# The last stage of a Fourier-layer and whitening kernel: expansion of the conv spectrum in float32r on two row tiles, results 512 columns at a time

## The chip, the cores and the metric

The kernel runs on one core of one Trainium2 chip. The metric is the device time of one execution in microseconds (us). The engines are named as the profile names them: PE (TensorE, matrix products; PEld is its weight load), DVE (VectorE), ACT (ScalarE), POOL (GpSimd), SP (SyncE, which issues the DMA transfers of this stage).

## The reference

`x` has shape (16, 64, 256, 256) in float32, 256 MiB. Two residual layers follow one another:

```
x = x + conv(gn(x))       # layer 0: rfft2, 32 x 17 low modes times a complex weight per head, irfft2, bias
x = x + whiten(gn(x))     # layer 1: per group of 16, inverse Cholesky factor of the covariance times the centred data
```

`gn` is a group normalization over two channels and the whole image (32 groups). The whitening runs over groups of 16 image columns, with the statistics taken over all batches, channels and rows.

## The kernel before

Two channels that share a normalization group are a pair; there are 512 pairs (NP), 64 units of 16 channels (NU). The first stage reads all of `x` and makes the spectra and the Gram matrices. A middle part multiplies the modes by the weights and works out statistics, covariance and whitening matrix. The last stage, which starts at about 1811 us of the trace, reads `x` again and writes the output, 512 KB in and 512 KB out per pair.

In the last stage each pair takes these steps.

- **Expansion** (L593 to L598, `expand`): the conv part of the pair is held as a small spectrum `C` of 128 rows x 34 columns (rows: channel of the pair, parity, cosine or sine, mode along the image's rows). POOL writes it three times side by side into `cs` (L814), and PE multiplies `cs` (128 x 102, the stationary side) by a table `hb` (128 x 512, float32: zero outside each channel's own 256 columns) into a PSUM bank, bank 0 for even and bank 1 for odd pairs. The result `v`, 102 x 512, has three equal copies one below the other.
- **Split**: ACT copies the bank to `v_h`, rounded to float32r (`high`, L743); DVE subtracts it in the middle copy, so that `v_r` holds the high part, the low part and the high part again (`split`, L1038 to L1044).
- **Turn** (L600 to L612): for each half of the image's columns, four transposes of the loaded `x_re` (L607) go into bank 2 or 3, and one float32r product of `v_r` with the table `ey_r` (L611) adds the conv part to them. ACT copies the bank to `xt_sb` (L753).
- **Whitening** (L614 to L632): ACT scales the whitening matrix `whit` by the pair's normalization into `wr` (`scaled`), POOL adds the identity into `wp` (L825, 128 x 2 x 128), and PE multiplies the transposed data by `wp` in 32 float32 products on four 64 x 64 tiles (L627, each in two passes), channel 0 into banks 4 and 5, channel 1 into banks 6 and 7.
- **Result** (L1046 to L1058): DVE adds one and subtracts another correction in four steps of 128 x 256 into `o_sb`; SP stores it (L404).

Each engine has its own program of four pairs in a loop; the order in it is written by hand, and engines wait for one another by semaphores. `nth(name, n)` waits for the n-th event of a name, on top of a head start (`HEAD`), which stands for buffers that are free at the beginning. PE works in the order turn(q), expand two pairs ahead, whitened(q - 1). SP's queue takes, for each pair, the wait for `x_re_used`, the load four pairs ahead, the wait for `o_ready`, and the store. `x_re` and `o_sb` have four buffers each.

Of the kernel before, what the change touches and what calls it, by code (L numbers as in the profile page):

```python
# [23 lines left out]
P = 128  # L24
# [14 lines left out]
COLS = dict(cut_mid=1, cut_low=1, hc=2 * KH, ew=2 * BL, hb=2 * H, e0=W, e1=W, rot=P, fold=KW + 1, eye=P, eye32=2 * BL, dc=1, hk=1, hh=1,  # L39
# [11 lines left out]
def tables():  # L51
# [19 lines left out]
    by_parity = hk_row.reshape(P, H // 2, 2).transpose(0, 2, 1).reshape(P, H)  # L71
    hb = by_parity[:, None, :] * (chan[:, None] == np.arange(2))[:, :, None]
    put("hb", hb.reshape(P, 2 * H))
# [56 lines left out]
def whiten_kernel(nc, x, w_re, w_im, bias, table, out):  # L130
# [21 lines left out]
    with ctx:  # L152
# [75 lines left out]
        whit, msum, mwhit = sb("whit", [P, 2, P]), sb("msum", [P, 2, P]), sb("mwhit", [P, 2, W])  # L228

        with nc.sbuf_tensor("spectrum", [P, NP * KW], f32) as reg1:  # L230
# [3 lines left out]
        v_h, v_r = sb("v_h", [P, 2, 512], f32r), sb("v_r", [P, 2, 512], f32r)  # L234
        ey_h, ey_r = sb("ey_h", [P, W], f32r), sb("ey_r", [P, W], f32r)
        xt_sb = sb("xt_sb", [P, 2, 2, 512])
        wr, wp = sb("wr", [P, 2, 2, P]), sb("wp", [P, 2, 2, P])
        cs = sb("cs", [P, 4, 3, KW])
# [10 lines left out]
            cs_ready w_scaled w_ready x_re_in0 x_re_in1 x_re_in2 x_re_in3 v_mm ey_in ey_high ey_ready v_high v_split xt2_mm xt2_copied o_begun o_mm o_ready x_re_used0 x_re_used1 x_re_used2 x_re_used3  # L249
# [4 lines left out]
                    tensor=dict(xt_mm=4, dt_mm=1, q_half=2, q_mm=2, v_mm=4, xt2_mm=4, o_mm=4,  # L254
# [3 lines left out]
                    vector=dict(v_split=2, d_copied=1, diag_done=1, rot_read=1, q_read=2, o_ready=1),  # L258
                    gpsimd=dict(gram_used=2, w_ready=2))
# [14 lines left out]
        def _(sp):  # L274
# [102 lines left out]

            sp.wait_ge(*nth("cov_ready", 1))
# [19 lines left out]
            sp.wait_ge(*nth("ms_ready", 1))  # L398
            def load(t, j):
                sp.dma_start(x_re[:, 2 * j:2 * j + 2], x_rows[:, ds(t * 8 + 2 * j, 2)]).then_inc(S[f"x_re_in{j}"], 16)  # L400

# [5 lines left out]
            for j in range(4):  # L407
                load(0, j)
# [11 lines left out]
        def _(pe):  # L420
# [172 lines left out]
            def expand(t, q):  # L593

                pe.wait_ge(*nth("cs_ready", t * 4 + q + 1))
                pe.wait_ge(*nth("v_split", t * 4 + q - 1))
                mm(bank[q % 2][0:3 * KW, :], cs[:, q].rearrange("p a b -> p (a b)"), T("hb"),  # L597
                   **one).then_inc(S["v_mm"], 1)  # L598

            def turn(t, q):  # L600

                pe.wait_ge(*nth(f"x_re_in{q}", t * 16 + 16))
                for half in range(2):
                    pe.wait_ge(*nth("xt2_copied", t * 8 + 2 * q + half - 1))
                    for c in range(2):
                        for r in range(2):
                            mm(bank[2 + half][:, H * c + P * r:H * c + P * r + P],  # L607
                               x_re[:, 2 * q + c, r, P * half:P * half + P], T("eye"), start=c == 0 and r == 0,
                               stop=False, is_transpose=True, skip_group_check=True)
                    pe.wait_ge(*nth("v_split", t * 4 + q + 1))  # L610
                    mm(bank[2 + half][:, :], ey_r[0:3 * KW, P * half:P * half + P], v_r[0:3 * KW, q % 2],  # L611
                       start=False, stop=True, skip_group_check=True).then_inc(S["xt2_mm"], 1)  # L612

            def whitened(t, q):  # L614
                e = q % 2
                pe.wait_ge(*nth("w_ready", t * 4 + q + 1))
                pe.wait_ge(*nth("xt2_copied", t * 8 + 2 * q + 2))
                for c in range(2):
                    pe.wait_ge(*nth("o_ready", t * 8 + 2 * q + c - 1))
                    pe.sem_inc(S["o_begun"], 1)  # L620
                    for r in range(2):
                        for half in range(2):
                            for rows in range(2):
                                k = slice(KH * rows, KH * rows + KH)
                                for cols in range(2):
                                    h0, at = H * c + P * r + KH * cols, P * r + KH * half
# [3 lines left out]
                            if c == 0 and r == 0 and half == 0:  # L630
                                ins.then_inc(S[f"x_re_used{q}"], 1)
                    ins.then_inc(S["o_mm"], 1)  # L632

            def four(t, first=False, last=False):

                for q in range(4):
                    turn(t, q)
                    if q < 2:
                        expand(t, q + 2)
                    elif not last:  # L640
                        expand(t + 1, q - 2)
# [5 lines left out]
            pe.wait_ge(*nth("ey_ready", 1))  # L647
            expand(0, 0)
            expand(0, 1)
# [11 lines left out]
        def _(act):  # L661
# [74 lines left out]
            copy(mwhit[:, :, :], bank[4][:, 0:W].unsqueeze(1).to_broadcast([P, 2, W]),  # L736
                 scale=1.0 / ROWS).then_inc(S["mw_ready"], 1)
            def scaled(t, q):
                act.wait_ge(*nth("w_ready", t * 4 + q - 1))
                copy(wr[:, q % 2].rearrange("p a b -> p (a b)"), flat(whit[:, :, :]),  # L740
                     scale=r1[:, ds(t * 4 + q, 1)]).then_inc(S["w_scaled"], 1)

            def high(t, q):  # L743
                act.wait_ge(*nth("v_mm", t * 4 + q + 1))
                act.wait_ge(*nth("v_split", t * 4 + q - 1))
                copy(v_h[0:3 * KW, q % 2], bank[q % 2][0:3 * KW, :]).then_inc(S["v_high"], 1)

            def four(t, last=False):
                for q in range(4):
                    act.wait_ge(*nth("o_mm", t * 8 + 2 * q - 2))  # L750
# [3 lines left out]
                    if not (last and q == 3):  # L754
                        scaled(*((t, q + 1) if q < 3 else (t + 1, 0)))
                    if not (last and q >= 2):
                        n, m = (t, q + 2) if q < 2 else (t + 1, q - 2)
                        high(n, m)

            scaled(0, 0)  # L760
            for q in range(2):
                high(0, q)
# [5 lines left out]
        def _(pool):  # L768
# [41 lines left out]
            pool.wait_ge(*nth("ey_in", 16))  # L810
            nc.gpsimd.tensor_copy(ey_h[:, :], ey_f).then_inc(S["ey_high"], 1)
            def spectrum_of(t, q):
                pool.wait_ge(*nth("v_mm", t * 4 + q - 3))
                nc.gpsimd.tensor_copy(cs[:, q], C[:, ds(t * 4 + q, 1)].to_broadcast([P, 3, KW])  # L814
                                      ).then_inc(S["cs_ready"], 1)

            def four(t, last=False):
                for q in range(4):
                    if not (last and q >= 2):
                        spectrum_of(*((t, q + 2) if q < 2 else (t + 1, q - 2)))  # L820
# [279 lines left out]
```

## Time and profile before

| | us |
|---|---|
| Median of 3 runs | 3609.13 (3603.41 to 3613.36) |
| The profiled execution | 3615.33 |
| Its span | 3613.5 |
| PE busy | 3219.1 (89% of the span) |
| DVE busy | 1632.0 (45%) |
| ACT busy | 1616.6 (45%) |
| POOL busy | 647.1 (18%) |
| DMA | 1002.06 MB, mean 277 GB/s |

Busy time is the time in which at least one instruction of the engine is recorded. Products on PE are pipelined, so a record is longer than the time for which it keeps the next one away; the distance between two starts tells the latter. The span begins with the first and ends with the last recorded event. A weight load (PEld) runs beside products.

### The profile page before, as it was taken

How to read it: one execution, taken by the hardware profiler on the slowest of the kernel's cores; microseconds unless marked ns; L12 is line 12 of the kernel's file. 1: busy time of each engine (PE TensorE's matmuls, PEld its weight loads, DVE VectorE, ACT ScalarE, POOL GpSimd, SP SyncE). 2: the span in 40 equal slices, each digit the busy share in tenths (PEclk: the TensorE clock that was granted, in tenths of full speed). 3: DMA queues.
4: the chain of work that ended last, by engine and by line, in shares of the span. 5: the costliest groups of instructions: out<-in, count | busy, mean ns of one | idle time of the engine just before them, and what ended most of it. 6: DMA issues, size and time to landing. Idle time of an engine off the chain costs nothing.

```text
span 3613.5 us, 204588 instructions
## 1 busy us (share of the span) xinstructions
PE 3219.1 (89%) x84613; PEld 2208.9 (61%) x84613; DVE 1632.0 (45%) x3336; ACT 1616.6 (45%) x4008; POOL 647.1 (18%) x1178
## 2 busy tenths in 40 slices
PE   5999999999999744166499999999999999999999
PEld 3666666666666434022267777777777767777776
DVE  0111111111111322855556666666666666666666
ACT  1333333333333323000056666666666666666665
POOL 1000000000000010455322222222222222222222
PEclk7999999999999755599799999999999999999999
DMA  9999999999999684199588888888888888888888
GB/s 212 309 305 305 307 302 304 310 307 306 301 303 304 167 112 62 41 349 355 186 266 299 299 300 299 300 298 301 299 299 300 298 301 298 301 299 300 301 299 288
DMA packets 630398, 1002.06 MB, mean 277 GB/s; under 512 B 103728, under 2 KB 202176, under 8 KB 630336
## 3 DMA queue, kind: packets, MB, share of 16 engines
q1 hardware_dynamic: 602688, 917.23, 80.0%
q10 hardware_dynamic: 27648, 83.90, 8.4%
q8 instruction: 52, 0.85, 0.1%
q14 instruction: 10, 0.08, 0.0%
HBM read 639.69 MB, written 361.28 MB: 277 GB/s over the span
## 4 chain that ended last, share of the span: by engine, by line
PE 84%; issue 5%; DMA 5%; DVE 3%; POOL 2%; SPq 0%; POOLq 0%; ACT 0%; DVEq 0%; ACTq 0%
PE bank L627 15%; PE bank L607 15%; PE bank L448 15%; PE bank L597 12%; PE bank L440 10%; PE bank L611 7%; PE bank L457 5%; DMA reg<-gram_d 4%; PE bank L469 2%; PE bank L534 2%; POOL reg L805 1%; POOL reg L801 1%; DVE reg L952 1%; DVE tmp L946 1%; DMA reg<-in_x_dram 1%
## 5 line engine op out<-in xcount | busy, mean ns | idle before, releaser
L663 ACT ACTIVATE xt_sb<-bank 128x512 f32<-128x512 f32 x1024 | 611.4, 597 | 697.4 <-PE bank L611 658.3
L1052 DVE SCALAR_TENSOR_TENSOR o_sb<-bank,m,mwhit 128x256 f32<-128x256 f32 x2048 | 846.4, 476 | 1.7 <-PE bank L627 1.7
L627 PEld LDWEIGHTS bank<-wp,xt_sb 64*64 64x64 f32 x32768 | 524.6, 134 | 398.6 <-issue 398.5
L607 PE MATMUL bank<-tab,reg 128*128 128x128 f32 x4096 | 643.3, 279 | 20.7 <-issue 20.4
L1043 DVE SCALAR_TENSOR_TENSOR v_r<-v_h,tab,bank 102x512 fp32r<-102x512 f32 x512 | 382.7, 747 | 607.3 <-ACT v_h L663 606.8
L627 PE MATMUL bank<-wp,xt_sb 64*64 64x64 f32 x32768 | 595.0, 221 | 0.8 <-DVE o_sb L1052 0.8
L825 POOL TENSOR_TENSOR wp<-wr,tab 128x256 f32<-128x256 f32 x512 | 326.3, 637 | 1356.4 <-PE bank L627 1351.4
L448 PE MATMUL bank<-reg,tab 128*64 128x256 f32 x4096 | 565.6, 396 | 3.4 <-issue 3.3
L607 PEld LDWEIGHTS bank<-tab,reg 128*128 128x128 f32 x4096 | 469.3, 140 | 99.3 <-issue 38.6
L597 PE MATMUL bank<-tab,cs 128*102 128x512 f32 x1024 | 525.0, 594 | 1.9 <-DVE ey_r L1035 1.9
L663 ACT ACTIVATE xh<-bank 128x256 f32<-128x256 f32 x512 | 196.3, 383 | 734.5 <-PE bank L448 726.7
L611 PE MATMUL bank<-v_r,ey_r 102*128 102x512 f32 x1024 | 488.6, 477 | 0.0
L440 PE MATMUL bank<-reg 128*32 128x32 f32 x32768 | 405.1, 199 | 38.5 <-DMA reg<-in_x_dram 20.6
L440 PEld LDWEIGHTS bank<-reg 128*32 128x32 f32 x32768 | 358.3, 110 | 106.0 <-issue 96.0
L663 ACT ACTIVATE reg<-bank 128x256 f32<-128x256 f32 (+4 forms) x800 | 290.8, 366 | 162.5 <-PE bank L534 122.1
L448 PEld LDWEIGHTS bank<-reg,tab 128*64 128x64 f32 x4096 | 252.8, 137 | 101.4 <-issue 8.3
L663 ACT ACTIVATE v_h<-bank 102x512 fp32r<-102x512 f32 x512 | 305.7, 597 | 3.6 <-PE bank L597 3.6
L865 DVE TENSOR_TENSOR gmask<-gram,tab 128x512 f32<-128x512 f32 x64 | 44.3, 692 | 480.2 <-ACT gram L663 480.2
L663 ACT ACTIVATE wr<-whit,ssq 128x256 f32<-128x256 f32 x512 | 255.4, 499 | 0.0
L558 PE MATMUL bank<-reg 128*64 128x290 f32 x1024 | 156.6, 429 | 93.4 <-DMA reg<-xh_d 80.5
L457 PE MATMUL bank<-tab,xh 128*128 128x128 f32 x1024 | 225.7, 302 | 0.3 <-ACT xh L663 0.3
L457 PEld LDWEIGHTS bank<-tab,xh 128*128 128x128 f32 x1024 | 103.1, 141 | 200.0 <-issue 200.0
(122 smaller groups left out, 1771.8 us busy)
## 6 DMA issues: line engine op xcount, KB each, us to landing
reg<-in_x_dram SPq DMA_DIRECT2D x256, 1024.0 KB, 8.5
reg<-in_x_dram SPq DMA_DIRECT2D x512, 512.0 KB, 3.9
out_dram<-o_sb SPq DMA_DIRECT2D x512, 512.0 KB, 3.0
xh_d<-xh ACTq DMA_DIRECT2D x128, 512.0 KB
reg<-xh_d SPq DMA_DIRECT2D x128, 512.0 KB, 5.9
gram_d<-gram ACTq DMA_DIRECT2D x64, 256.0 KB
reg<-gram_d SPq DMA_DIRECT2D x64, 256.0 KB, 4.8
spec_d<-psu SPq DMA_DIRECT2D x512, 8.5 KB
```

Of the source, the lines that this page charges most:

```text
L440: ins = mm(bank[q // 4][BL * j:BL * j + BL, at:at + BL], blk, blk, start=q % 4 == 0 and c == 0 and t == 0 and half == 0, stop=c == 1 and t ...
L448: ins = mm(bank[2 + q % 2][KH * c:KH * c + KH, 0:W], hc[:, t], x_in[:, 2 * q + c, t], start=t == 0, stop=t == 1, skip_group_check=True)
L457: ins = mm(bank[4 + q % 2][:, P * half:P * half + P], xh[:, q, P * half:P * half + P], T("eye"), start=half == 0, stop=True, is_transpose= ...
L558: ins = mm(bank[2 + e][KH * c:KH * c + KH, 0:W + KW], cr[:, e, q], crs[:, e, q], start=q < 2, stop=q >= PAIRS - 2)
L597: mm(bank[q % 2][0:3 * KW, :], cs[:, q].rearrange("p a b -> p (a b)"), T("hb"), **one).then_inc(S["v_mm"], 1)
L607: mm(bank[2 + half][:, H * c + P * r:H * c + P * r + P], x_re[:, 2 * q + c, r, P * half:P * half + P], T("eye"), start=c == 0 and r == 0, ...
L611: mm(bank[2 + half][:, :], ey_r[0:3 * KW, P * half:P * half + P], v_r[0:3 * KW, q % 2], start=False, stop=True, skip_group_check=True).the ...
L627: ins = mm(bank[4 + 2 * c + rows][KH * cols:KH * cols + KH, at:at + KH], xt_sb[k, e, half, h0:h0 + KH], wp[k, e, half, KH * rows:KH * rows ...
L663: copy = lambda o, i, **k: nc.scalar.activation(o, i, ACT.Copy, **k)
L825: nc.gpsimd.tensor_tensor(out=wp[:, e], in0=wr[:, e], in1=T("eye").unsqueeze(1).to_broadcast([P, 2, P]), op=ALU.add).then_inc(S["w_ready"], 1)
L1043: v.scalar_tensor_tensor(out=v_r[r3, e], in0=v_h[r3, e], scalar=T("cut_mid", 3 * KW), in1=bank[e][r3, :], op0=ALU.mult, op1=ALU.add).then_ ...
L1052: ins = v.scalar_tensor_tensor(out=by_rows(o_sb[:, q, 2 * c:2 * c + 2])[:, rows], in0=bank[4 + 2 * c + rows][:, 0:W].rearrange("p (g w) -> ...
```

## The change

The change is in the last stage, with a few preparations ahead of it.

- **Expansion**: `expand(m, e)` does two pairs at once. The spectrum is split by POOL into a high and a low part (`cs_h`, `cs_l`, both float32r, L818 and L821), the table into `hk_h` and `hk_l` (once, by ACT and DVE). Three float32r products are added up: high by high, low by high, high by low. Each channel takes its own 64 rows (a row tile) and its own bank: channel 0 bank 0, channel 1 bank 1, with 256 columns per pair. These are 12 products of 102 x 256 per two pairs. The table `hb` with its zeros goes. Both banks are used anew by every call.
- **Split**: for two pairs at once, one channel at a time, and on DVE it now comes behind the result and the mixing of the same step.
- **Whitening matrix**: `scaled` on ACT and the addition on POOL become one DVE instruction per pair (`mixed`, L1040), 128 x 2 x 64, from `whit64`, which holds only the diagonal 64 x 64 blocks.
- **Whitening**: the same 32 products; a pair now fills two banks with both channels (4 and 5, or 6 and 7), so consecutive pairs use different banks, and one event (`o_mm`) per pair follows the last product.
- **Result**: two DVE steps of 128 x 512 instead of four of 128 x 256.
- **Loads**: `x_re_used` follows the last transpose of the turn; the first four loads are issued once the loop over units has read its last data, ahead of the store of the covariance.

The core of the diff:

```diff
-            def expand(t, q):
-                pe.wait_ge(*nth("cs_ready", t * 4 + q + 1))
-                pe.wait_ge(*nth("v_split", t * 4 + q - 1))
-                mm(bank[q % 2][0:3 * KW, :], cs[:, q].rearrange("p a b -> p (a b)"), T("hb"),
-                   **one).then_inc(S["v_mm"], 1)
+            def expand(m, e):
+                pe.wait_ge(*nth("cs_ready", m + 1))
+                pe.wait_ge(*nth("v_split", m * 2))
+                for q in range(2):
+                    for i, (a, b) in enumerate(((cs_h, hk_h), (cs_l, hk_h), (cs_h, hk_l))):
+                        for c in range(2):
+                            k = slice(KH * c, KH * c + KH)
+                            ins = mm(bank[c][0:3 * KW, W * q:W * q + W], a[k, e, q].rearrange("p a b -> p (a b)"),
+                                     b[k, :], start=i == 0, stop=i == 2, skip_group_check=True)
+                ins.then_inc(S["v_mm"], 1)
...
+                    if half == 1:
+                        ins.then_inc(S[f"x_re_used{q}"], 1)
-                    pe.wait_ge(*nth("v_split", t * 4 + q + 1))
+                    pe.wait_ge(*nth("v_split", t * 4 + 2 * (q // 2) + 2))
...
-                                    ins = mm(bank[4 + 2 * c + rows][KH * cols:KH * cols + KH, at:at + KH],
-                                             xt_sb[k, e, half, h0:h0 + KH], wp[k, e, half, KH * rows:KH * rows + KH],
-                                             start=r == 0 and half == 0, stop=True, skip_group_check=True)
+                                    ins = mm(bank[4 + 2 * e + rows][KH * cols:KH * cols + KH, at:at + KH],
+                                             xt_sb[k, e, half, h0:h0 + KH], wp[k, e, half],
+                                             start=c == 0 and r == 0 and half == 0, stop=True, skip_group_check=True)
...
+            def mixed(t, q):
+                dve.wait_ge(*nth("o_mm", t * 4 + q - 1))
+                v.scalar_tensor_tensor(out=wp[:, q % 2], in0=whit64[:, :, :], scalar=r1[:, ds(t * 4 + q, 1)],
+                                       in1=T("eye64").unsqueeze(1).to_broadcast([P, 2, KH]),
+                                       op0=ALU.mult, op1=ALU.add).then_inc(S["w_ready"], 1)
```

The order of PE's instructions in the loop. Each row is a line of the kernel, its operation, what it writes and reads, and the shape of the output. Ahead of the change, one pair:

```order
L607 MATMUL bank2<-tab,reg3 128x128 x4
L610 REGISTER_ALU
L611 MATMUL bank2<-v_r,ey_r 128x512
L604 REGISTER_ALU
L607 MATMUL bank3<-tab,reg3 128x128 x4
L611 MATMUL bank3<-v_r,ey_r 128x512
L597 MATMUL bank1<-tab,cs 102x512
L627 MATMUL bank4<-wp,xt_sb 64x64 x2
L627 MATMUL bank5<-wp,xt_sb 64x64 x2
```

With the change, from the second half of a pair's turn (L614 are the transposes, L620 the product with `ey_r`) into the expansion, whose second half is the same six rows again, followed by the whitening L637:

```order
L614 MATMUL bank3<-tab,reg3 128x128 x4
L620 MATMUL bank3<-v_r,ey_r 128x512
L597 REGISTER_ALU
L598 ISA
L603 MATMUL bank0<-hk_h,cs_h 102x256
L603 MATMUL bank1<-hk_h,cs_h 102x256
L603 MATMUL bank0<-hk_h,cs_l 102x256
L603 MATMUL bank1<-hk_h,cs_l 102x256
L603 MATMUL bank0<-hk_l,cs_h 102x256
L603 MATMUL bank1<-hk_l,cs_h 102x256
```

One wide float32 product for each pair has become twelve narrow float32r products behind every second one, alternating between banks 0 and 1.

The order of DVE's instructions in the loop. Ahead of the change, L1043 is the split and L1052 the result:

```order
L1043 SCALAR_TENSOR_TENSOR v_r<-v_h,tab,bank1 102x512
L1047 ISA
L1049 ISA
L1052 ISA
L1052 SCALAR_TENSOR_TENSOR o_sb<-bank4,m0,mwhit 128x4x64
L1052 SCALAR_TENSOR_TENSOR o_sb<-bank5,m0,mwhit 128x4x64
L1049 REGISTER_ALU
L1052 SCALAR_TENSOR_TENSOR o_sb<-bank6,m0,mwhit 128x4x64
L1052 SCALAR_TENSOR_TENSOR o_sb<-bank7,m0,mwhit 128x4x64
```

With the change, the even step: L1060 is the result of the pair before, L1040 the mixing, L1049 the split:

```order
L1060 SCALAR_TENSOR_TENSOR o_sb<-bank6,m0,mwhit 128x8x64
L1060 SCALAR_TENSOR_TENSOR o_sb<-bank7,m0,mwhit 128x8x64
L1039 ISA
L1040 ISA
L1040 SCALAR_TENSOR_TENSOR wp<-whit64,ssq,tab 128x128
L1046 ISA
L1048 ISA
L1049 SCALAR_TENSOR_TENSOR v_r<-v_h,tab,bank0 102x512
L1048 REGISTER_ALU
L1049 SCALAR_TENSOR_TENSOR v_r<-v_h,tab,bank1 102x512
```

The split has moved from the head of a step to its end, behind the two results and the mixing.

## Rows read from the trace of the kernel before

**Rows 1.** The page: busy shares (part 1) and the chain that ended last (part 4).

```profile
PE 3219.1 (89%) x84613; PEld 2208.9 (61%) x84613; DVE 1632.0 (45%) x3336; ACT 1616.6 (45%) x4008; POOL 647.1 (18%) x1178
...
PE 84%; issue 5%; DMA 5%; DVE 3%; POOL 2%; SPq 0%; POOLq 0%; ACT 0%; DVEq 0%; ACTq 0%
PE bank L627 15%; PE bank L607 15%; PE bank L448 15%; PE bank L597 12%; PE bank L440 10%; PE bank L611 7%; PE bank L457 5%; DMA reg<-gram_d 4%; PE bank L469 2%; PE bank L534 2%; POOL reg L805 1%; POOL reg L801 1%; DVE reg L952 1%; DVE tmp L946 1%; DMA reg<-in_x_dram 1%
```

**Rows 2.** Groups by line, 1850 to 3600 us: line, engine, shapes, count | busy us, mean ns | idle.

```profile
L607 PE MATMUL bank<-tab,reg 128*128 128x128 f32 x4000 | 628.4, 279 | 20.5 <-issue 20.4
...
L627 PE MATMUL bank<-wp,xt_sb 64*64 64x64 f32 x32000 | 580.7, 221 | 0.0
...
L597 PE MATMUL bank<-tab,cs 128*102 128x512 f32 x1000 | 511.5, 592 | 0.0
L611 PE MATMUL bank<-v_r,ey_r 102*128 102x512 f32 x1000 | 477.2, 477 | 0.0
...
L825 POOL TENSOR_TENSOR wp<-wr,tab 128x256 f32<-128x256 f32 x500 | 318.7, 637 | 1325.9 <-PE bank L627 1325.9
...
L663 ACT ACTIVATE wr<-whit,ssq 128x256 f32<-128x256 f32 x500 | 249.4, 499 | 0.0
```

**Rows 3.** Timeline of PE: start us, us, what, count; one pair, then a loop's end.

```profile
2505.83 0.66 PE L607 MATMUL bank<-tab,reg 128*128 128x128 f32 x4
2506.24 0.47 PE L611 MATMUL bank<-v_r,ey_r 102*128 102x512 f32 x1
2506.55 0.60 PE L607 MATMUL bank<-tab,reg 128*128 128x128 f32 x4
2506.91 0.48 PE L611 MATMUL bank<-v_r,ey_r 102*128 102x512 f32 x1
2507.23 1.02 PE L597 MATMUL bank<-tab,cs 128*102 128x512 f32 x2
2508.18 1.16 PE L627 MATMUL bank<-wp,xt_sb 64*64 64x64 f32 x64
2509.27 0.66 PE L607 MATMUL bank<-tab,reg 128*128 128x128 f32 x4
...
2515.06 1.16 PE L627 MATMUL bank<-wp,xt_sb 64*64 64x64 f32 x64
2516.39 0.65 PE L607 MATMUL bank<-tab,reg 128*128 128x128 f32 x4 [0.17 <-issue]
```

**Rows 4.** Timeline of PE in the last pairs of the stage.

```profile
3601.56 0.66 PE L607 MATMUL bank<-tab,reg 128*128 128x128 f32 x4
...
3602.64 0.48 PE L611 MATMUL bank<-v_r,ey_r 102*128 102x512 f32 x1
3603.05 1.33 PE L627 MATMUL bank<-wp,xt_sb 64*64 64x64 f32 x64
...
3607.78 1.36 PE L627 MATMUL bank<-wp,xt_sb 64*64 64x64 f32 x64 [0.81 <-DVE o_sb L1052]
```

**Rows 5.** Timeline of DVE beside the pair of rows 3: the split, then four results.

```profile
2505.67 0.75 DVE L1043 SCALAR_TENSOR_TENSOR v_r<-v_h,tab,bank 102x512 fp32r<-102x512 f32 x1 [1.38 <-ACT v_h L663]
2506.34 1.65 DVE L1052 SCALAR_TENSOR_TENSOR o_sb<-bank,m,mwhit 128x256 f32<-128x256 f32 x4
```

**Rows 6.** Timeline of all engines ahead of the last stage, for hand-overs and DVE widths.

```profile
1741.91 1.20 PE L558 MATMUL bank<-reg 128*64 128x290 f32 x8 [0.22 <-DMA reg<-xh_d]
...
1743.16 0.46 DVE L980 TENSOR_TENSOR reg<-bank,reg 128x290 f32<-128x290 f32 x1 [0.96 <-PE bank L558]
...
1745.23 0.44 DVE L973 TENSOR_TENSOR reg<-reg,ssq_part 128x272 f32 x1
...
1769.01 0.28 DVE L1001 TENSOR_SCALAR rows<-reg 1x256 f32<-1x256 f32 x1
1769.40 0.17 PEld L575 LDWEIGHTS bank<-tab,reg 35*32 35x32 f32 x2 [1.36 <-DVEq L1002]
...
1774.76 0.23 DVE L1010 SCALAR_TENSOR_TENSOR cov<-tab,cov 128x64 f32<-128x64 f32 x1
```

**Rows 7.** Stretches: length, busy us of PE, PEld, DVE, ACT, POOL, clock, DMA share, GB/s.

```profile
2502.00:2505.00 3.00, 2.83 (x44) 1.79 (x39) 2.29 (x5) 1.62 (x4) 0.85 (x2) 1.00 1.01 341
2505.50:2508.40 2.90, 2.90 (x52) 1.92 (x48) 2.32 (x5) 1.59 (x5) 0.85 (x2) 1.00 1.01 338
...
1812.00:1816.00 4.00, 2.10 (x5) 0.99 (x5) 0.58 (x1) 0.99 (x2) 2.04 (x6) 0.50 1.05 396
2000.00:3500.00 1500.00, 1482.28 (x32582) 1055.12 (x32584) 991.93 (x2141) 914.36 (x1715) 363.55 (x856) 1.00 0.89 299
200.00:1100.00 900.00, 896.57 (x31007) 604.88 (x31007) 103.79 (x198) 349.01 (x1382) 0.00 (x0) 1.00 1.00 305
1570.00:1740.00 170.00, 110.17 (x736) 46.63 (x736) 99.42 (x184) 0.00 (x0) 98.22 (x93) 1.00 1.08 355
```

More of the change, by code:

```diff
@@ L753, in four @@
                         copy(xt_sb[:, q % 2, half], bank[2 + half][:, :]).then_inc(S["xt2_copied"], 1)
[L754 to L762, printed above, removed]
+                    if q == 0:
+                        high(t * 2 + 1)
+                    elif q == 2 and not last:
+                        high(t * 2 + 2)
+            act.wait_ge(*nth("ey_in", 16))
+            copy(ey_h[:, :], ey_f).then_inc(S["ey_high"], 1)
+            copy(hk_h[:, :], T("hk_rows")).then_inc(S["hk_high"], 1)
+            high(0)
             with act.Fori(0, NP // 4 - 1) as t:
@@ new lines, in split @@
+            def split(m, e):
+                dve.wait_ge(*nth("xt2_mm", m * 4 - 4))
+                for c in range(2):
+                    dve.wait_ge(*nth("v_high", m * 2 + c + 1))
+                    v.scalar_tensor_tensor(out=v_r[r3, e, c].rearrange("p a b -> p (a b)"),
+                                           in0=v_h[r3, c].rearrange("p a b -> p (a b)"),
+                                           scalar=T("cut_mid", 3 * KW), in1=bank[c][r3, :],
+                                           op0=ALU.mult, op1=ALU.add).then_inc(S["v_split"], 1)
@@ new lines, in result @@
+                for rows in range(2):
+                    part = lambda a: a.rearrange("p (n k w) -> p k n w", k=2, w=KH)[:, rows]
+                    v.scalar_tensor_tensor(
+                        out=part(o_sb[:, q].rearrange("p a w -> p (a w)")),
+                        in0=bank[4 + 2 * e + rows][:, :].rearrange("p (n w) -> p n w", w=KH),
+                        scalar=m1[:, ds(t * 4 + q, 1)],
+                        in1=part(mwhit[:, :, :].rearrange("p a w -> p (a w)")),
+                        op0=ALU.add, op1=ALU.subtract).then_inc(S["o_ready"], 1)
@@ L1060, in four @@
             def four(t, first=False, last=False):
                 for q in range(4):
-                    if not (last and q >= 2):
-                        split(*((t, q + 2) if q < 2 else (t + 1, q - 2)))
                     if q >= 1:
@@ L1067, in four @@
                         result(t - 1, 3)
+                    if not (last and q == 3):
+                        mixed(*((t, q + 1) if q < 3 else (t + 1, 0)))
+                    if q == 0:
+                        split(t * 2 + 1, 1)
+                    elif q == 2 and not last:
+                        split(t * 2 + 2, 0)
+            mixed(0, 0)
             split(0, 0)
-            split(0, 1)
             four(0, first=True)
```

140 lines of the change are left out of this document (59 added, 81 removed).

## Prediction

> **What bounds the kernel now.** I read the page first: its busy shares and the chain that ended last [rows 1]. TensorE (PE) is busy for 89% of the span and carries 84% of the chain; three of the chain's four longest entries (L627, L607, L597), and L611 behind them, are lines of the last stage, the only one that the change touches, apart from a few setup steps. Then the groups by line between 1850 and 3600 us [rows 2]: 1000 products L597 are 500 channel pairs, so a pair takes 1750 / 500 = 3.50 us, and all 512 pairs 1792 us. PE's idle time there is 20 us. Then the timeline of PE [rows 3], where the reader should take differences of start times, since records overlap. One pair: four transposes (2505.83 to 2506.24, 0.41 us), L611 (0.31), four transposes (0.36), L611 (0.32), expansion L597 in two passes (2507.23 to 2508.18, 0.95), whitening L627 (1.09). Sum 3.44; at the loop's end L627 to L607 takes 1.33 instead of 1.09, 0.24 more once in four pairs, which makes 3.50. The granted clock from 2000 to 3500 us is 1.00 [rows 7]. DMA is the next thing to look at: its share is 0.89 at 299 GB/s [rows 7].
>
> **Part 1, the expansion (removed 0.95 us per pair on the path).** It becomes twelve float32r products of 256 columns per two pairs. No row shows such a product on 64 rows. Upper bound: L611, float32r with 512 columns, holds PE for 0.31 to 0.32 us [rows 3], so 256 columns cost at most 0.155. Lower: the last transpose starts at 2506.55 + 0.60 - 0.27 = 2506.88, 0.03 us ahead of L611, and needs its own pitch of (0.60 - 0.27) / 3 = 0.11 first, which leaves L611 0.23 for 512 columns, 0.11 for 256. I take 0.11, since in these rows the transposes' part is plainly inside L611's record. Do two row tiles run together? L627 uses four 64x64 tiles: 64 records in 1.09 us are 17 ns each, far under the 218 ns of one record [rows 2, 3], and its tiles include two row halves. So I count six steps of 0.11 = 0.66 us. Going from L611 to 64-row tiles costs 0.09: at the stage's end, where no expansion follows, L611 to L627 is 0.41 us (3602.64 to 3603.05) against 0.32 to L597 [rows 4]. E = 0.75 us per two pairs, against 1.90: 1.15 saved if nothing else ends later. Bounds of E: 0.66 (no switch) to 12 x 0.155 + 0.09 = 1.95 (one after the other).
>
> The Trainium skill states in TensorEngine Tiling (Array Packing), Key Properties, that changing the tiling mode drains TensorE. The 0.09 us between the two followers of L611 agrees with a small drain; by the page the sum would hold one such price more per two pairs, and by the rows it does.
>
> **Part 2, what PE then waits for.** PE's own work for two pairs: transposes and L611 up to the expansion 1.40, E 0.75, L627 1.09, the second pair 1.49 to its L627 [rows 4] and 1.09 again: 5.82, with half of the loop's 0.24 5.94, or 2.97 us per pair. But VectorE (DVE) now issues, in the even step, the two results of the pair before, the mixing of a whitening matrix, and only then both splits, and the next even pair's first L611 needs both splits. Before, the split stood first. The chain from the end of PE's L627 slot: the last product ends 0.07 later (2508.18 + 1.16 against 2509.27) [rows 3]; PE to DVE 0.05 (1741.91 + 1.20 to 1743.16) [rows 6]; two results of 512 columns at the pitch of a 512-column step, 2505.67 to 2506.34 = 0.67 each [rows 5]; the mixing of 128 columns, between 0.23 (64 columns) and 0.44 (272) [rows 6], taken as 0.30 less 0.07 of overlap: 0.23; splits 0.67 and 0.75 [rows 5]; DVE to PE 0.11 (1769.01 + 0.28 to 1769.40) [rows 6]. Sum 0.07 + 0.05 + 1.34 + 0.23 + 1.42 + 0.11 = 3.22. PE reaches that L611 on its own after 1.49 + 1.09 + 0.41 = 2.99, or 3.23 across the loop's end. So PE waits 0.23 us at half of the even pairs, and the loop's cost goes under it. From that L611 on: 0.99 to the expansion, E, 1.09. The cycle is 3.22 + 0.99 + 0.75 + 1.09 = 6.05, 3.03 us per pair.
>
> The Trainium skill, TensorEngine Tiling (Array Packing), PSUM Bottleneck, says that tiling speeds TensorE but not the evacuation of PSUM, which may become the bottleneck. By busy time the rows say no: that work alone would allow 2.3 us per pair on DVE. By its place in the order they say yes, with the 0.23 us above.
>
> **Part 3, what lies beside.** ScalarE: six copies of 0.60 per two pairs, 3.6 of 6.05 us, since the scaling (0.50 per pair) goes; both v_h copies end before DVE gets to the splits. DVE: four results and two splits at 0.67 and two mixings, 4.5 us. GpSimd: two operations of 204 columns per two pairs, each at most the 0.64 of its 256-column step [rows 2], one cycle ahead. If one of these ran late by x, the cycle would grow by x; none is within 1 us. Each pair's load is now released after the last transpose instead of inside L627, so SP issues it directly behind a store; its four buffers give it some 9 us. The first four loads, moved ahead of the covariance store, pass SP before cov_d is ready and are landed before it: nothing. Start and end: the copy of mwhit is twice as wide (+0.5 us), two copies and a subtraction come ahead of the first expansion, the wide results end 0.4 later, and a wait of 0.81 on o_sb in the last pairs goes [rows 4]: about +1 us in all.
>
> **Part 4, DMA.** A pair moves 2 x 0.524 = 1.049 MB. At 3.03 us that asks for 346 GB/s. Over two bursts with a share of 1.01 the engines moved 341 and 338 GB/s [rows 7]: 3.08 and 3.10 us per pair. Bounds: reads alone ran at 396 GB/s, and at 355 in the loop before (2.65 and 2.95 us); the first stage, mixed and at share 1.00, ran at 305 (3.44). I take 338, since those rows are the same transfers. So my forecast is that DMA ends last by a hair, at **3.10 us per pair**: 512 x 3.10 = 1587 us.
>
> **The sum.** The profiled execution took 3615.3 us (span 3613.5). 3615.3 - 1792 + 1587 + 1 = 3411; the median of the runs, 3609.1, stands 0.17% below that execution, so 3405.
>
> **The rivals.** (a) DMA gives no floor, as queued stores and loads overlap better than the bursts do: the DVE chain sets 3.03 (1551 us, 3369), or, if its terms are 0.2 too long, PE does with 2.97 (1521 us, 3339). For: the 396 of reads. Against: the dip when a store hands over to a load is inside the bursts. (b) DMA is worse than the bursts when it never rests: at 305 GB/s 3.44 us, 1761 us, 3579. Against: that stage also moves pieces under 512 B. (c) The change doesn't do what it says, since float32r on 64 rows runs one tile at a time: E = 12 x 0.11 + 0.09 = 1.41, cycle 6.71, 1718 us, 3536. (d) **Slower**: one at a time, and each as long as half of L611's full hold, 0.155: E = 1.95, cycle 7.25, 1856 us, 3674. It decides from E = 7.00 - 5.30 = 1.70, 0.134 us per product. For it: no row has this form. Against: L627's tiles.
>
> **How the numbers follow.** Forecast (3.07 to 3.20 us per pair) 0.46; (a) 0.28; (b) 0.12; (c) 0.09; (d) 0.04; no change 0.01. A measurement here can tell about 0.3% from no change. Cases faster by more: all but (d) and a tail of (b): 0.94; same 0.02; slower 0.04. The range runs from PE's own bound, 3330 with a little of E's switch gone, to (c), 3540; most of (b), (d) and the ends of (a) and (c) are left out, under 2 in 10.
>
> **What would show it.** In the changed kernel's groups the idle time ahead of the transposes should be put down to loads (DMA, reg from in_x), with a DMA share over 0.97 and 335 to 345 GB/s; if (a), the idle time stands ahead of L620 with DVE v_r behind it, some 30 us or more in 256 cycles. The twelve expansion products should start in pairs, the group taking 0.7 to 0.8 us up to L637; 1.4 or more is (c), 1.9 (d). The result steps should last 0.75 us each. I am wrong if PE's idle time stays under 20 us while the stage takes over 3.2 us per pair, or if a copy on ScalarE is what PE waits for.

## The result, and the profile after

The changed kernel takes **3447.43 us** (median of 4 runs, 3440.18 to 3449.89) against 3608.82 (median of 4, 3603.41 to 3613.36): a ratio of 0.955, interval 0.953 to 0.957. The profiled execution took 3449.89 us, its span is 3448.1. The forecast was 3405, the range 3330 to 3540: the time lies in the range, 42 us above the forecast.

The page of the changed kernel, busy shares and chain, to be read beside [rows 1]:

```profile
PE 3045.5 (88%) x86661; PEld 2265.0 (66%) x86661; DVE 1615.9 (47%) x2827; ACT 1414.5 (41%) x3498; POOL 454.7 (13%) x665
...
PE 72%; DVE 11%; issue 7%; DMA 7%; SPq 2%; DVEq 1%; ACT 0%; POOL 0%; ACTq 0%; POOLq 0%
PE bank L450 15%; PE bank L637 12%; PE bank L442 10%; PE bank L614 9%; PE bank L603 7%; PE bank L620 7%; DMA reg<-xh_d 5%; PE bank L459 5%; DVE v_r L1049 5%; PE bank L471 2%; PE bank L536 2%; PE bank L560 1%; DVE wp L1040 1%; SPq L307 1%; DVE o_sb L1060 1%
```

PE is still busy for 88% of the span, but its share of the chain has fallen from 84% to 72%, and DVE's has risen from 3% to 11%; `DVE v_r L1049`, the split, was not among the entries of before and has 5% of the span. L603 is the expansion (7% of the chain, against 12% for L597).

The groups by line, 1850 to 3430 us (line, engine, shapes, count | busy us, mean ns | idle), to be read beside [rows 2]:

```profile
L1060 DVE SCALAR_TENSOR_TENSOR o_sb<-bank,m,mwhit 128x512 f32<-128x512 f32 x995 | 699.9, 745 | 447.2 <-PE bank L637 447.2
L614 PE MATMUL bank<-tab,reg 128*128 128x128 f32 x3976 | 624.3, 279 | 16.9 <-issue 0.2
...
L637 PE MATMUL bank<-wp,xt_sb 64*64 64x64 f32 x31808 | 577.2, 221 | 0.0
...
L620 PE MATMUL bank<-v_r,ey_r 102*128 102x512 f32 x994 | 481.3, 484 | 6.5
...
L603 PE MATMUL bank<-hk_h,cs_h 64*102 64x256 f32 x992 | 160.3, 320 | 0.0
```

31808 records L637, 64 to a pair, are 497 pairs, so a pair takes 1580 / 497 = 3.18 us, against 3.50. For 512 pairs that is 1628 us against 1792. A result step of 512 columns lasts 745 ns. The idle column says little here: 6.5 us ahead of L620 in 1580 us. It counts only time in which no record of PE runs at all.

So the timeline of PE, two pairs and then a loop's end (start us, us, what, count), to be read beside [rows 3]:

```profile
2502.38 0.36 PE L603 MATMUL bank<-hk_h,cs_h 64*102 64x256 f32 x2
2502.58 0.28 PE L603 MATMUL bank<-hk_h,cs_l 64*102 64x256 f32 x2
...
2503.05 0.28 PE L603 MATMUL bank<-hk_l,cs_h 64*102 64x256 f32 x2
2503.26 1.16 PE L637 MATMUL bank<-wp,xt_sb 64*64 64x64 f32 x64
2504.35 0.66 PE L614 MATMUL bank<-tab,reg 128*128 128x128 f32 x4
...
2505.84 1.16 PE L637 MATMUL bank<-wp,xt_sb 64*64 64x64 f32 x64
2506.94 0.66 PE L614 MATMUL bank<-tab,reg 128*128 128x128 f32 x4
2507.65 0.50 PE L620 MATMUL bank<-v_r,ey_r 102*128 102x512 f32 x1
2507.99 0.60 PE L614 MATMUL bank<-tab,reg 128*128 128x128 f32 x4
2508.34 0.48 PE L620 MATMUL bank<-v_r,ey_r 102*128 102x512 f32 x1
2508.75 0.36 PE L603 MATMUL bank<-hk_h,cs_h 64*102 64x256 f32 x2
...
2509.63 1.16 PE L637 MATMUL bank<-wp,xt_sb 64*64 64x64 f32 x64
...
2512.22 1.16 PE L637 MATMUL bank<-wp,xt_sb 64*64 64x64 f32 x64
2513.52 0.65 PE L614 MATMUL bank<-tab,reg 128*128 128x128 f32 x4
2513.99 0.50 PE L620 MATMUL bank<-v_r,ey_r 102*128 102x512 f32 x1
```

From expansion to expansion (2502.38 to 2508.75) two pairs take 6.37 us. Again the differences of starts tell more than the records. Within the pair at 2506.94, the first L620 starts 0.71 us behind its transposes, where it took 0.41 before. In a row of records that overlap, no idle time appears, and still 0.30 us are lost. At the loop's end (2513.52 to 2513.99) it is 0.47, since there PE itself comes later.

DVE in the same stretch, to be read beside [rows 5]: the two results of a pair, the mixing, both splits, then the next results.

```profile
2504.61 1.41 DVE L1060 SCALAR_TENSOR_TENSOR o_sb<-bank,m,mwhit 128x512 f32<-128x512 f32 x2 [1.81 <-PE bank L637]
2505.93 0.34 DVE L1040 SCALAR_TENSOR_TENSOR wp<-whit,ssq,tab 128x128 f32<-128x128 f32 x1
2506.19 1.40 DVE L1049 SCALAR_TENSOR_TENSOR v_r<-v_h,tab,bank 102x512 fp32r<-102x512 f32 x2
2507.51 1.41 DVE L1060 SCALAR_TENSOR_TENSOR o_sb<-bank,m,mwhit 128x512 f32<-128x512 f32 x2
```

The splits end at 2506.19 + 1.40 = 2507.59, and L620 starts at 2507.65. That is the wait. In the next cycle, which holds the loop's end, the splits end at 2513.94 (2512.54 + 1.40) and L620 starts at 2513.99. The waits of all engines from 2000 to 3400 us, those of PE (who waited <- for whom: us in total, times, longest):

```profile
PEld bank L620 <- DVE v_r L1049: 31.9, 110, 0.3
PEld bank L614 <- issue: 29.4, 110, 0.3
```

PE's weight load waits for the split, 110 times in 220 cycles: once in each loop of four pairs, at the even pair inside it. No wait of PE for a load is listed. The stretch from 2000 to 3400 us (columns as in [rows 7]) and the transfers (KB each, median us to landing):

```profile
2000.00:3400.00 1400.00, 1379.31 (x35210) 1136.43 (x35212) 1004.68 (x1762) 764.89 (x1321) 208.52 (x440) 1.00 0.96 330
```

```profile
reg<-in_x_dram SPq DMA_DIRECT2D x512, 512.0 KB, 4.9
out_dram<-o_sb SPq DMA_DIRECT2D x512, 512.0 KB, 4.0
```

DMA moves 330 GB/s at a share of 0.96, and a load is landed 4.9 us after its issue.

### The profile page after: what moved, and what is told of

It reads as the page before. It is cut to its first block, busy times and chain, and to the rows that moved or that the text cites. A ratio compares the mean times of both kernels' runs of the same rounds, so it can differ in the third digit from the quotient of the medians.

```text
span 3448.1 us, 204857 instructions
## 1 busy us (share of the span) xinstructions
PE 3045.5 (88%) x86661; PEld 2265.0 (66%) x86661; DVE 1615.9 (47%) x2827; ACT 1414.5 (41%) x3498; POOL 454.7 (13%) x665
## 4 chain that ended last, share of the span: by engine, by line
PE 72%; DVE 11%; issue 7%; DMA 7%; SPq 2%; DVEq 1%; ACT 0%; POOL 0%; ACTq 0%; POOLq 0%
PE bank L450 15%; PE bank L637 12%; PE bank L442 10%; PE bank L614 9%; PE bank L603 7%; PE bank L620 7%; DMA reg<-xh_d 5%; PE bank L459 5%; DVE v_r L1049 5%; PE bank L471 2%; PE bank L536 2%; PE bank L560 1%; DVE wp L1040 1%; SPq L307 1%; DVE o_sb L1060 1%
## 5 line engine op out<-in xcount | busy, mean ns | idle before, releaser
L1060 DVE SCALAR_TENSOR_TENSOR o_sb<-bank,m,mwhit 128x512 f32<-128x512 f32 x1024 | 720.1, 745 | 460.3 <-PE bank L637 460.3
L614 PE MATMUL bank<-tab,reg 128*128 128x128 f32 x4096 | 644.6, 279 | 17.0 <-issue 0.2
L637 PE MATMUL bank<-wp,xt_sb 64*64 64x64 f32 x32768 | 595.2, 221 | 0.7 <-issue 0.6
L637 PEld LDWEIGHTS bank<-wp,xt_sb 64*64 64x64 f32 x32768 | 524.8, 134 | 104.0 <-issue 103.8
L614 PEld LDWEIGHTS bank<-tab,reg 128*128 128x128 f32 x4096 | 471.2, 140 | 96.3 <-issue 34.1
L620 PE MATMUL bank<-v_r,ey_r 102*128 102x512 f32 x1024 | 496.6, 485 | 7.8 <-DVE v_r L1049 1.2
L1049 DVE SCALAR_TENSOR_TENSOR v_r<-v_h,tab,bank 102x512 fp32r<-102x512 f32 x512 | 358.4, 742 | 6.1 <-ACT v_h L671 6.1
L671 ACT ACTIVATE v_h<-bank 102x512 fp32r<-102x512 f32 x512 | 277.5, 594 | 102.1 <-PE bank L603 102.1
L818 POOL CAST cs_h<-reg 128x204 fp32r x256 | 90.6, 354 | 1371.0 <-PE bank L603 1324.1
L620 PEld LDWEIGHTS bank<-v_r,ey_r 102*128 102x128 f32 x1024 | 193.5, 189 | 46.7 <-DVE v_r L1049 38.9
L560 PEld LDWEIGHTS bank<-reg 128*64 128x64 f32 x1024 | 67.0, 139 | 183.9 <-DMA reg<-xh_d 94.8
```

The costliest lines, as they stand in the source:

```text
L560: ins = mm(bank[2 + e][KH * c:KH * c + KH, 0:W + KW], cr[:, e, q], crs[:, e, q], start=q < 2, stop=q >= PAIRS - 2)
L614: ins = mm(bank[2 + half][:, H * c + P * r:H * c + P * r + P], x_re[:, 2 * q + c, r, P * half:P * half + P], T("eye"), start=c == 0 and r ...
L620: mm(bank[2 + half][:, :].rearrange("p (c h) -> p c h", c=2), ey_r[0:3 * KW, P * half:P * half + P], v_r[0:3 * KW, q // 2, :, q % 2], star ...
L637: ins = mm(bank[4 + 2 * e + rows][KH * cols:KH * cols + KH, at:at + KH], xt_sb[k, e, half, h0:h0 + KH], wp[k, e, half], start=c == 0 and r ...
L671: copy = lambda o, i, **k: nc.scalar.activation(o, i, ACT.Copy, **k)
L818: nc.gpsimd.tensor_copy(cs_h[:, e], three).then_inc(S["cs_high"], 1)
```

## The experiments

Kernels were measured on more than one chip, and the kernel before differs between them by up to 0.5% (3608.8 to 3626.4 us). So ratios to the kernel before on the same chip are compared; 0.001 of a ratio is 3.6 us. Where a kernel ran only once, the ratio has no interval.

### What the expansion costs, and why

**All products on one row tile.**

```diff
-                            k = slice(KH * c, KH * c + KH)
+                            k = slice(0, KH)
```

> In the changed kernel both channels' products read the same 64 rows, so that all twelve lie on one row tile; the second channel's expansion is then wrong, the rest is as before. If the two tiles run at the same time in the changed kernel, six more steps of about 0.117 us follow one another here: 0.70 us per two pairs, 179 us more than the changed kernel. If they took turns anyway, or if something else ends last, the time is the changed kernel's.

Measured: 3631.71 us against 3617.43, one run, a ratio of 1.004, about 176 us above the change. PE's expansion (each row is two products, channel 0 and 1):

```profile
2503.67 0.48 PE L603 MATMUL bank<-hk_h,cs_h 64*102 64x256 f32 x2
2503.99 0.39 PE L603 MATMUL bank<-hk_h,cs_l 64*102 64x256 f32 x2
2504.23 0.39 PE L603 MATMUL bank<-hk_l,cs_h 64*102 64x256 f32 x2
...
2505.25 1.16 PE L637 MATMUL bank<-wp,xt_sb 64*64 64x64 f32 x64
```

Two products take 0.235 us here and 0.117 in the change (2502.58 to 2503.05 in four steps). The whole expansion takes 1.58 us instead of 0.88. So in the change the two row tiles do run at the same time. Without that this change, as it stands, would have gained nothing. The sizes agree: from expansion to expansion a cycle is 7.05 us here, and (7.05 - 6.37) x 256 = 174 us.

**One float32 product in place of three float32r ones, on the same two tiles.**

```diff
-                    for i, (a, b) in enumerate(((cs_h, hk_h), (cs_l, hk_h), (cs_h, hk_l))):
+                    for i, (a, b) in enumerate(((cs_f, T("hk_rows")),)):
```

> The changed kernel with one float32 product per pair and channel instead of three float32r products, still on two row tiles and two banks (GpSimd copies the spectrum instead of taking a difference). It tells what float32r itself brings from what the row tiles and the lost zeros bring. The expansion before, 512 columns in float32, held PE for 0.95 us, so 256 columns are taken as 0.475. Theory tiles (most of the saving comes from the two row tiles at the same time, float32r brings little): 2 steps of 0.475 and about 0.1 for the change of tiles, 1.05 us against the 0.88 measured, so 0.17 more in each of 256 cycles, 44 us, a ratio of about 0.967. Theory float32r (float32 products do not run on two row tiles at the same time): 4 x 0.475 + 0.1 = 2.0 us, 1.1 more in each cycle, 287 us, a ratio of about 1.035. If the ratio is 0.955, the three float32r products bring nothing over one float32 product.

Measured: 3493.33 us against 3619.14, a ratio of 0.9653, interval 0.9634 to 0.9672, 37 us above the change. PE's expansion of two pairs and the whitening behind it (two records for each product):

```profile
2506.11 1.11 PE L604 MATMUL bank<-tab,cs_f 64*102 64x256 f32 x8
2507.15 1.16 PE L638 MATMUL bank<-wp,xt_sb 64*64 64x64 f32 x64
```

The expansion takes 1.04 us. Before the change it took 1.90 for two pairs. So 0.86 of the 1.02 us that the change takes off it come from the two row tiles and the lost zeros, and 0.16 from float32r (0.16 x 256 = 41 us, near the 37 measured). One float32 product takes (1.04 - 0.18) / 2 = 0.43 us, if the group's first and last step take 0.18 beyond the others here as they do in the change, which was not measured apart; three float32r products take 3 x 0.117 = 0.35 us, that is about 0.8 of it. The Trainium skill says in FP8 and Floating Point Precision, TensorE Precision Notes, that true float32 takes four passes through the array. An estimate from that, with one pass taken for a float32r product, is 0.75; the trace is near it, though it shows two records for each float32 product.

### What sets the pace of a pair

**Four result steps of 256 columns, the width of before.**

```diff
-                    v.scalar_tensor_tensor(
-                        out=part(o_sb[:, q].rearrange("p a w -> p (a w)")),
...
+                    for c in range(2):
+                        h = slice(4 * c, 4 * c + 4)
+                        ins = v.scalar_tensor_tensor(
+                            out=part(o_sb[:, q].rearrange("p a w -> p (a w)"))[:, h],
```

> In the changed kernel the result is written in four steps of 128 x 256 again, in the same place. Four at 0.39 us instead of two at 0.66: 0.24 us more in front of the splits. Theory O: the chain from TensorE's last whitening product to the next L620 grows by that, 61 us, about 3509 us. Theory D, or VectorE off the path: no change, about 3448 us.

Measured: 3531.04 us against 3626.4, a ratio of 0.9742, interval 0.9719 to 0.9765, 69 us above the change. Waits of PE, 2000 to 3300 us:

```profile
PEld bank L620 <- DVE v_r L1049: 83.9, 197, 0.5
...
PE bank L620 <- DVE v_r L1049: 29.6, 98, 0.3
```

The wait for the split is now there in all 197 cycles, and longer. A cycle takes 6.63 us instead of 6.37, 0.26 x 256 = 67 us. DVE's work between the whitening and the split goes into the time one to one: in the change, DVE's order sets the pace.

**The split at the head of DVE's step.**

```diff
             def four(t, first=False, last=False):
                 for q in range(4):
+                    if q == 0:
+                        split(t * 2 + 1, 1)
+                    elif q == 2 and not last:
+                        split(t * 2 + 2, 0)
                     if q >= 1:
                         result(t, q - 1)
...
-                    if q == 0:
-                        split(t * 2 + 1, 1)
-                    elif q == 2 and not last:
-                        split(t * 2 + 2, 0)
```

> In the changed kernel the two splits move back to the head of their step on VectorE, ahead of the result and the mixing; nothing else. The changed kernel's profiled execution shows 6.36 us per two pairs. Theory O (the order on VectorE makes TensorE wait, DMA has room left): TensorE's own work of 1.40 + 0.88 + 1.09 + 1.49 + 1.09 and half of the loop's 0.21 is left, 6.05 us per two pairs, 0.31 x 256 = 79 us less, about 3369 us. Theory D (DMA ends last): at the 330 GB/s of the changed kernel nothing changes, about 3448 us; at the 338 of the bursts 3.10 us per pair, about 3406 us, with TensorE waiting for loads.

Measured: 3466.25 us against 3626.4, a ratio of 0.9559, interval 0.9543 to 0.9575. No gain: the ratio is the change's own, as theory D has it for 330 GB/s (3448 us beside the change's 3447), and far from theory O (3369). Whether theory D's reason, DMA's rate, is the right one is tested further below. The wait for the split is gone, and another has come (2000 to 3300 us):

```profile
PEld bank L614 <- issue: 71.0, 157, 1.2
...
PE bank L614 <- DMA reg<-in_x_dram: 43.8, 109, 1.0
```

Where it comes from is read in three engines. DVE does the splits as soon as they can be had, and the results behind them:

```profile
2502.38 1.41 DVE L1049 SCALAR_TENSOR_TENSOR v_r<-v_h,tab,bank 102x512 fp32r<-102x512 f32 x2 [1.54 <-ACT v_h L671]
2503.70 1.40 DVE L1060 SCALAR_TENSOR_TENSOR o_sb<-bank,m,mwhit 128x512 f32<-128x512 f32 x2
```

SP stores these results, and only then issues the load that stands behind that store in its queue:

```profile
2505.27 0.38 SPq L408 DMA_DIRECT2D out_dram<-o_sb  x1
2506.18 0.38 SPq L380 DMA_DIRECT2D reg<-in_x_dram  x1
```

And PE waits for it until 2512.20, six microseconds later. The first row is the second half of the turn that set the buffer free, the second the start of the turn that waits:

```profile
2499.89 0.60 PE L614 MATMUL bank<-tab,reg 128*128 128x128 f32 x4
...
2512.20 0.65 PE L614 MATMUL bank<-tab,reg 128*128 128x128 f32 x4 [0.45 <-DMA reg<-in_x_dram]
```

The buffer of this load was free once the last transpose of its pair had ended (2499.89 + 0.60 = 2500.49). The load was issued 5.7 us later, at 2506.18, and its pair is the fourth one on, which starts at 2512.20; loads take 6.0 us to land here (median). The results, moved behind the splits, hold up the stores, and the stores hold up the loads.

### Is DMA the floor?

**The split first, and the loads one place earlier in SP's queue.** Each load now stands ahead of the store that it stood behind.

```diff
+            def loads_and_stores(t, first=False):
                 for j in range(4):
                     sp.wait_ge(*nth(f"x_re_used{j}", t))
                     load(t, j)
-                    store(t - 1, j)
+                    if j >= 1:
+                        store(t - 1, j - 1)
+                    elif not first:
+                        store(t - 2, 3)
```

> Splits at the head of the step as in the first kernel, and SP issues each load one place earlier: load j of a round stands ahead of the store of pair j - 1 of the round before, not behind it. The first kernel waited for loads at 330 GB/s although the kernel with one product reached 343. Theory L (the loads come late because they stand behind a store that waits for its result): DMA gets to 343 GB/s, 3.06 us per pair instead of 3.18, 61 us less than the first kernel, ratio to before about 0.939. Theory F (330 is what DMA gives beside this work): the first kernel's ratio, 0.956, with waits for loads as there.

Measured: 3411.49 us against 3617.43, a ratio of **0.943**, interval 0.9413 to 0.9448, 43 us under the change. The stretch from 2000 to 3300 us, and the starts of two expansions (the first row of each; L611 is the expansion here):

```profile
2000.00:3300.00 1300.00, 1282.77 (x33729) 1081.85 (x33722) 980.23 (x1686) 732.76 (x1265) 200.97 (x422) 1.00 1.00 340
```

```profile
2501.88 0.36 PE L611 MATMUL bank<-hk_h,cs_h 64*102 64x256 f32 x2
...
2507.94 0.37 PE L611 MATMUL bank<-hk_h,cs_h 64*102 64x256 f32 x2
```

6.06 us per two pairs, with 0.2 more at every loop's end, which makes 3.08 us per pair. The waits of PE in this stretch list neither a split nor a load; what is left of PE itself is the loop's end:

```profile
PE bank L622 <- issue: 17.2, 105, 0.2
```

So PE's own work ends last here, at 3.08 us per pair. That is why the ratio is 0.943 and not theory L's 0.939 (3.06) or the 3369 us of theory O above: the latter's 6.05 us per two pairs left out 0.09 between the last L620 and the expansion.

**The loads one place earlier, the split where the change has it.** The same edit of SP's queue alone.

> The changed kernel with SP's loads one place earlier and VectorE's order left as it is. In the changed kernel TensorE waited for the splits and for no load, so by theory O (the splits set its pace) and by theory L nothing changes: ratio to before 0.955. If it gets faster, loads were late in the changed kernel too.

Measured: 3457.43 us against 3617.43, a ratio of 0.9551, interval 0.9525 to 0.9578: the time of the change, with its wait (2000 to 3300 us; L628 is the product with `ey_r` here):

```profile
PEld bank L628 <- DVE v_r L1057: 29.6, 102, 0.3
```

The loads were not what it waited for.

**The split first, and the stores from ScalarE's queue.** SP issues loads only.

```diff
                     load(t, j)
-                    store(t - 1, j)
...
+            def stored(t, j):
+                act.wait_ge(*nth("o_ready", t * 8 + 2 * j + 2))
+                act.dma_start(out_rows[:, ds(t * 8 + 2 * j, 2)],
+                              o_sb[:, j].rearrange("p (c r) w -> p c r w", c=2)).then_inc(S[f"out_stored{j}"], 16)
```

> Splits at the head of the step, and the stores are issued by ScalarE on its own queue two steps behind, so that SP's queue holds loads alone and issues each as soon as its buffer is free. Theory L: 3.03 to 3.06 us per pair, ratio 0.935 to 0.939. Theory F: 0.956. If two queues mix reads and writes finer and that costs DMA, as in the first stage (305 GB/s, 3.44 us per pair): about 0.99.

Measured: 3406.25 us against 3617.43, a ratio of **0.9421**, interval 0.94 to 0.9441. The same as with the earlier loads, by another way.

**One product in place of three, on top of each of these.** With less work on PE, what comes next must show.

```diff
-                    for i, (a, b) in enumerate(((cs_h, hk_h), (cs_l, hk_h), (cs_h, hk_l))):
+                    for i, (a, b) in enumerate(((cs_h, hk_h),)):
```

With the split first and SP's queue as in the change:

> The splits at the head of the step as in the first kernel, and of the three products only high by high: eight of twelve products per two pairs are left out, so the conv part is coarser. It shows how fast the transfers of this stage can go. Theory O: four steps of 0.117 less than in the first kernel, 6.05 - 0.47 = 5.58 us per two pairs, about 3248 us, DMA at 376 GB/s. Theory D: the time stops where DMA does, 3406 us at 338 GB/s, 3330 us at 355, with loads as what TensorE waits for.

Measured: 3410.98 us against 3626.4, one run, a ratio of 0.941; 196 cycles in 1200 us, 3.06 us per pair. The stretch from 2000 to 3200 us, and PE's wait for loads in it:

```profile
2000.00:3200.00 1200.00, 1106.91 (x29818) 914.36 (x29820) 913.19 (x1571) 664.94 (x1178) 186.23 (x392) 1.00 1.00 343
```

```profile
PE bank L614 <- DMA reg<-in_x_dram: 91.7, 160, 1.5
```

Seen alone, this looks like a DMA floor: share 1.00, PE waiting for loads 160 times. But the same omission with the stores in ScalarE's queue:

> The kernel of e9 (splits first, stores issued by ScalarE, loads alone in SP's queue) with only the product high by high of each expansion: 8 of 12 products are left out, so the conv part is only approximate. It tells what holds e9 at 3.08 us per pair, PE's own work or DMA. Leaving out four steps of 0.117 us takes 0.47 us from PE per two pairs, 0.235 per pair. Theory PE (the two queues could move more than 343 GB/s): 2.85 us per pair, 118 us below e9, a ratio of about 0.909. Theory DMA (a floor of 3.06 us per pair, as with one product and one queue): at most 10 us below e9, a ratio of about 0.939, DMA share 1.00 near 343 GB/s, and waits for loads ahead of the transposes.

Measured: 3287.39 us against 3619.14, one run, a ratio of 0.908. And with one queue and the loads one place earlier:

> The kernel of e7 (splits first, every load one place earlier in SP's queue, so that it no longer stands behind the store of its own pair) with only the product high by high: 8 of 12 products of each expansion are left out, so the conv part is only approximate. It tells why the same omission stopped at 3.06 us per pair with one queue in the old order (e5) and went to 2.84 with two queues (e10). Theory order (in e5 a load stood behind a store that waited for DVE): the earlier place does as much as the second queue, 2.84 to 2.90 us per pair, 365 to 369 GB/s, a ratio of about 0.908 to 0.917. Theory queue (one queue moves no more than 343 GB/s of loads and stores mixed, in any order): 3.06 us per pair, a ratio of about 0.940, with waits for loads ahead of the transposes.

Measured: 3285.62 us against 3616.39, one run, a ratio of 0.909. The stretch from 2000 to 3200 us, and PE's expansion, the whitening behind it and the next expansion:

```profile
2000.00:3200.00 1200.00, 1185.82 (x32081) 984.39 (x32080) 982.61 (x1690) 715.41 (x1268) 200.60 (x422) 1.00 1.02 369
```

```profile
2500.42 0.48 PE L611 MATMUL bank<-hk_h,cs_h 64*102 64x256 f32 x4
2500.84 1.16 PE L645 MATMUL bank<-wp,xt_sb 64*64 64x64 f32 x64
...
2506.21 0.48 PE L611 MATMUL bank<-hk_h,cs_h 64*102 64x256 f32 x4
```

211 cycles in 1200 us are 2.84 us per pair, and PE's own work: 3.08 less 4 steps of 0.117 for two pairs is 2.85. The same transfers of the same size in the same single queue now run at 369 GB/s, and no wait for a load is left. What looked like a floor at 343 GB/s was the place of the loads behind the stores. Where DMA's own floor lies, the runs do not show: at 369 GB/s, too, PE waits for no load. With all twelve products none asks for more than 340, so a higher rate of the stage is shown only beside less work on PE.

## Why the prediction was right and wrong

**What bounds the kernel, and the direction: right.** The expansion on PE was on the path, and cutting it cut the time. The rest of the kernel hardly moved: 3615.3 - 1792 + 1628 + 1 = 3452 us by the sum of the prediction, against 3449.9.

**The step that failed: "DMA ends last by a hair, at 3.10 us per pair".** The rate of two bursts with a share of 1.01, 341 and 338 GB/s [rows 7], was taken for the most that DMA can do. Such short stretches do not tell it: at a share of 1.00 to 1.02, stretches of 3 us show 298 and 292 GB/s in the run with both edits (at 2100 and 2200 us), and 360 in the run with the loads alone earlier (at 2200 us). The runs with one product and the same transfers reach 369 GB/s at a share of 1.02 over 1200 us, and at that rate a pair's 1.049 MB take 2.84 us. In the change itself PE has no wait for loads in 1400 us at 330 GB/s, and moving the loads alone changes nothing (0.9551). So no DMA floor ended last, and none of the signs named for it came: the share was 0.96 and not over 0.97, the rate 330 and not 335 to 345, and no idle time ahead of the transposes is put down to loads. That the forecast came within 42 us is luck: this wrong floor stood in for terms of the chain that were too small.

**The mechanism that ruled is that of rival (a), the DVE chain, mis-sized.** The chain was worked out in part 2 and put at a chance of 0.28 as what ends last. The sign named for it was there, with some 30 us: 31.9 us of waiting ahead of L620 with DVE's v_r behind it, at half of the even pairs. It stands at the weight load's wait, while PE's own idle time ahead of L620 is 6.5 us. By its terms, from the end of the whitening's slot to L620 and on to the next whitening's end:

| term | predicted us | in the change us | from |
|---|---|---|---|
| PE to DVE, with the last product's end | 0.12 | 0.26 | 2504.35 to 2504.61 |
| two results | 1.34 | 1.32 | 2504.61 to 2505.93 |
| mixing | 0.23 | 0.26 | 2505.93 to 2506.19 |
| two splits | 1.42 | 1.40 | 2506.19 to 2507.59 |
| DVE to PE | 0.11 | 0.06 | 2507.59 to 2507.65 |
| L620 to the expansion | 0.99 | 1.10 | 2507.65 to 2508.75 |
| expansion | 0.75 | 0.88 | 2508.75 to 2509.63 |
| whitening | 1.09 | 1.10 | 2509.63 to 2510.73 |
| two pairs | 6.05 | 6.38 | the sums (6.37 from expansion to expansion) |

The DVE steps themselves were right to 0.03 us each. Two terms were too small. The hand-over from PE to DVE came from a row with eight products ahead of it [rows 6]; behind 64 products on four tiles the result starts 0.16 to 0.19 us after the last record's end, not 0.05. What makes it longer was not tried. And the expansion was taken as six equal steps and one change of tiles of 0.09. The four middle steps are 0.117 us, near the 0.11 predicted, but the first takes 0.20 and the last 0.21, and the change of tiles stands once more ahead of the first, in the 0.41 from L620 to L603 (0.32 to L597 in rows 3). That is three prices of about 0.09 where the prediction had one. (6.37 - 6.05) x 256 = 82 us, which takes rival (a)'s 3369 to 3451.

The prediction names the Trainium skill there: TensorEngine Tiling (Array Packing), Key Properties, has a change of tiling mode drain TensorE. The trace agrees with a price at a change of tiles, 0.09 us on the way into the expansion and 0.09 at its last step, on the way out. Whether the first step's extra belongs to the same drain or to something else of a group's beginning was not tried apart; it is as large with all products on one row tile (0.32 against 0.235).

**The remark on busy time and place: right.** DVE is busy for 1005 of 1400 us and yet sets the pace by its order. But what the order costs was not what moving the split alone would bring back. From 3.18 us per pair in the change to PE's own 3.08 it costs 0.10 us, 51 us in all. Moving the split alone brings none of it (0.9559), moving the loads alone none (0.9551), and both together 43 us (0.943 and, with the stores moved to another queue instead, 0.9421).

**PE's own work: too small.** Part 2 put it at 2.97 us per pair; the runs in which nothing else waits show 3.08. The difference, 0.22 us per two pairs, is again the expansion: its two extra prices, 0.18, and six steps of 0.117 in place of 0.11, 0.04.

**Rivals (c) and (d)** fall with the expansion on one row tile: two products take 0.235 us there against 0.117, so the tiles run side by side in the change. **Rival (b)** falls with 330 to 369 GB/s. Of ScalarE, GpSimd and the stage's start and end the sum above leaves 2 us, and PE's waits list none for them.

## What to carry to other kernels

A transfer rate read from a busy stretch, even at a share of 1.01, need not be the most that the transfers can reach; before it is taken as a floor, look for what a load stands behind in its queue, and take work off the other engines to see whether the rate rises. Where two waits lie within a few per cent of each other, taking away either one can show nothing, so they have to be taken away together, as the split and the loads here. A short group of products on other tiles should be priced with its edges: here 0.27 us of edges beside 0.70 us of steps.

The versions with both edits, 0.943 and 0.9421 of the kernel before, beat the changed kernel by about 1.3%.

## What the runs showed that was not expected

- One core's mixed loads and stores of 512 KB went from 330 to 369 GB/s with nothing but less work on PE and another order on DVE and in SP's queue. The DMA share was 0.96 at 330, 1.00 at 340 and at 343, and 1.02 at 369: a share of 1.00 did not mark the end.
- Loads landed later in the runs with the split first: a median of 4.9 us in the change, 6.0 with the split first, 6.1 with earlier loads as well and with one product on top of that, but 5.4 with the stores in ScalarE's queue. In the runs with earlier loads the longer landing was hidden: PE had no wait for a load. What made it longer was not tried.
- PE lost 0.30 us per wait for the split, and the profile's idle column shows 6.5 us for all of L620: where records overlap, such a wait has to be read from the distance of starts, or from the wait of the weight load ahead of the product (31.9 us in 110 waits).
